# Expert blocks ordered by token tile, and the first 16 tiles of the next layer loaded and summed beside the last blocks

### What does this kernel compute?

```python
x = x + _L0_xattn_ref(_layernorm(x), ctx_1024)      # (32,128,256); scores masked by tril, no softmax
x = x + _L0_ffn_ref(_layernorm(x), w12, w3, gate_w) # 8 experts, top 2 of 8 for each token
x = x + _L1_xattn_ref(_layernorm(x), ctx_1024, ctx_1024, mask)  # softmax attention in each of 32 tiles
x = x + _L1_ffn_ref(_layernorm(x), w1, b1, w2, b2)  # ternary weights, activations rounded to 8 bits
# in _L0_ffn_ref:
topk_scores, topk_idx = jax.lax.top_k(scores, 2)
topk_probs = jax.nn.softmax(topk_scores, axis=-1)
h1, h2 = split(einsum('btd,ehd->bteh', x, w12))
expert_out = einsum('bteh,edh->bted', silu(h1) * h2, w3)
y = sum(total_probs[..., None] * expert_out, axis=-2)
```

### What was edited?

1. The second table (`late_tables`) lays out blocks 32 to 70 in two groups: first those of every expert that hold rows of tiles 0 to 19, then the others. All rows of tiles 0 to 19 are then in blocks 0 to 47.
2. Outputs of blocks 48 and up are kept in tiles 16 to 31 of `x_rows`, so that tiles 0 to 15 are free for layer 1.
3. Beside blocks 54 to 69 VectorE sums the two rows of tiles 0 to 15 and takes their moments; SyncE issues the loads ahead of blocks 56, 58, 63 and 67; GpSimd takes the norms of tiles 0 to 7 after handing out block 64; ScalarE makes the first query tile ahead of its last block output.
4. Layer 1 has no wait for `steps_done` except before the loads of tiles 16 to 31. Its context tiles wait only for the last weight copy (`held`).
5. Tiles 20 to 31 are routed as one route, beside the blocks; their rows are normalised and scattered beside blocks 11 to 22 (before: 2 to 7 and 13 to 18).

```diff
+EARLY = 16
+KEPT = 48
+ROWS_AT, SUMS_AT, NORMS_AT = (56, 58, 63, 67), 54, 64
...
-        batch_step = {1: 1, 2: 6, 3: 10, 4: 16, 5: 22, 6: 28}
+        batch_step = {1: 1, 2: 6, 3: 10, 4: 16, 5: 22}
-        late_z = {(t - 18 if t < 26 else t - 13): t for t in range(SOON, T)}
-        ROUTES = ((0, 4), (4, 8), (8, 14), (14, 20), (20, 26), (26, 32))
+        late_z = {t - 9: t for t in range(SOON, T)}
+        ROUTES = ((0, 4), (4, 8), (8, 14), (14, 20), (20, 32))
+        def kept_at(j):
+            return j % T if j < KEPT else EARLY + j % (T - EARLY)
...
+                if j == ROWS_AT[0]:
+                    for n in range(KEPT - HANDED, KEPT):
+                        sp.wait_ge(handed[n % HANDED], moved(n))
+                if j in ROWS_AT:
+                    beside["rows"](sp, ROWS_AT.index(j))
...
             for j in range(NB):
                 hand_out(j)
+                if j == NORMS_AT:
+                    beside["norms"](pool)
...
+            beside["q"](act)
             keep_y(NB - 1, (NB - 1) % 2)
...
+            def late_tables():
+                ...
+                ch.post(v.tensor_tensor(halves(length), ends_of[:, 1:3, :], ends_of[:, 0:2, :], ALU.subtract))
...
-                    table = block_tables(True)
+                    table = late_tables()
...
+                if SUMS_AT <= j < SUMS_AT + EARLY:
+                    beside["sum"](dve, j - SUMS_AT)
...
+        def load_own(sp, g):
+            sp.dma_start(X1[:, Q * g:Q * g + Q, :], by_token[:, 0, Q * g:Q * g + Q, :]).then_inc(x_in[g], 16)
+        def load_second(sp, g):
+            home = early_rows[g % 2] if Q * g < EARLY else rows[:, Q * g - EARLY:Q * g - EARLY + Q, :]
+            if Q * g < EARLY:
+                after(sp, x2_own, Q * (g - 1))
+            sp.dma_start(home, by_token[:, 1, Q * g:Q * g + Q, :]).then_inc(r_in[g % (RB // Q)], 16)
+        def early_quad(sp, g):
+            load_own(sp, g)
+            load_second(sp, g)
+        def early_sum(dve, t):
+            sum_own(dve, t)
+            if t:
+                moments_x(dve, t - 1)
+            if t == EARLY - 1:
+                moments_x(dve, t)
+        def first_q(act):
+            act.wait_ge(held, NB)
+            make_q(act, 0, 0)
...
-                sp.wait_ge(steps_done, 1)
-                load_x(0)
-                load_rows(0)
-                load(0)
-                load_x(1)
-                load_rows(1)
...
+                sp.wait_ge(held, NB)
+                for t in range(0, R, 2):
+                    load(t)
                 sp.dma_start(b1c[:, :], b1.rearrange("(p c) -> p c", c=F // P)).then_inc(b1_moved, 16)
...
+                sp.wait_ge(steps_done, 1)
+                for g in range(EARLY // Q, NQ - 1):
+                    load_x(g)
+                    load_rows(g)
...
             def tensor(pe):
-                pe.wait_ge(steps_done, 1)
...
             def vector(dve):
-                dve.wait_ge(steps_done, 1)
...
-                for t0 in (0, Q):
-                    for t in range(t0, t0 + Q):
-                        sum_own(t)
-                    for t in range(t0, t0 + Q):
-                        moments_x(t)
-                    if t0 == 0:
-                        first_norms()
-                        b1_parts()
```

More of the change, by code:

```diff
@@ L16 @@
 from contextlib import ExitStack
+from functools import partial
 from itertools import islice
@@ L860, in spread_of @@
             n = NB - NB1 if again else NB1
-            home = work if again else s
-            return home[:, E * T:E * T + 6 * n].rearrange("p (c j) -> p c j", c=6)
+            home = work[:, 2 * E * T:] if again else s[:, E * T:]
+            return home[:, 0:6 * n].rearrange("p (c j) -> p c j", c=6)
         def vector(dve):
@@ L1018, in low_w, with route_work @@
                                        op0=ALU.mult, op1=ALU.subtract).then_inc(w_low, 1)
+            def route_work(r):
+                if r == LAST:
+                    return [late_work[:, k, :, :] for k in range(4)]
+                return [a1, a2, a3, a4]
             def choose(r):
+                a1, a2, _, _ = route_work(r)
                 t0, t1 = ROUTES[r]
@@ L1098, in tell_tails, with block_tables @@
                 v.tensor_copy(tail_row[:, :], next_row[:, len(ROUTES) % 2, :]).then_inc(tables, 1)
[L1100 to L1109, removed]
+            def block_tables():
+                n = NB1
+                ends = next_row[:, SOON_ROUTES % 2, :]
+                over = s[:, 0:E * T].rearrange("p (e t) -> p e t", e=E)
+                small = s[:, E * T + 6 * n:E * T + 6 * n + 4 * E + 2]
                 n_e, bend, key, lead, found = (small[:, 0:E], small[:, E:2 * E], small[:, 2 * E:3 * E],
@@ L1117, in block_tables @@
                 every = g[:, 0:7 * E * E].rearrange("p (k c e) -> p k c e", k=E, c=7)
[L1118 to L1127, removed]
+                spread = spread_of(False)
+                ch = Chain(dve, tables, 0)
+                dve.wait_ge(put, PUT * SOON_ROUTES)
+                ch.post(v.scalar_tensor_tensor(out=n_e, in0=ends, scalar=float(P - 1), in1=exp_base[:, 0:E],
+                                               op0=ALU.subtract, op1=ALU.subtract))
                 yield
@@ L1135, in block_tables @@
                 yield
[L1136 to L1173, removed]
@@ new lines, in block_tables @@
+                ch.join()
+                ch.post(v.scalar_tensor_tensor(out=key, in0=nblk, scalar=float(E), in1=rev_e[:, :],
+                                               op0=ALU.mult, op1=ALU.add))
+                yield
+                ch.join()
+                ch.post(v.tensor_tensor(square, key.unsqueeze(1).broadcast_to([P, E, E]),
+                                        key.unsqueeze(2).broadcast_to([P, E, E]), ALU.is_gt))
+                yield
+                ch.join()
+                ch.post(v.tensor_reduce(bend, square, AX_X, ALU.add))
@@ L1195, in block_tables @@
                                                op0=ALU.mult, op1=ALU.add))
[L1196 to L1198 removed]
+                ch.post(v.tensor_tensor(hot, exp_e[:, 0:E + 1], found.broadcast_to([P, E + 1]), ALU.is_equal))
+                ch.post(v.tensor_tensor(taken, taken, blocks, ALU.min))
                 yield
@@ L1221, in block_tables, with halves @@
                 ch.post(v.tensor_copy(blk_scale[:, :, cols], wide[:, 3:6, :]))
-                assert start + ch.n == (TABLE2 if again else TABLE1), (start, ch.n)
+            def late_tables():
+                n = NB - NB1
+                K = 2 * E
+                over = work[:, 0:K * T].rearrange("p (k e t) -> p k e t", k=2, e=E)
+                spread = spread_of(True)
+                home = work[:, K * T + 6 * n:4 * (D + E)]
+                counts = home[:, 0:K].rearrange("p (k e) -> p k e", k=2)
+                ended = home[:, K:2 * K].rearrange("p (k e) -> p k e", k=2)
+                length, bend = home[:, 2 * K:3 * K], home[:, 3 * K:4 * K]
+                hot, lead = home[:, 4 * K:5 * K + 1], home[:, 6 * K:7 * K + 1]
+                found, led = home[:, 8 * K:8 * K + 1], home[:, 8 * K + 1:8 * K + 2]
+                one_hot, moved_on = home[:, 9 * K:9 * K + E + 1], home[:, 10 * K:11 * K + 1]
+                ranks = work[:, 0:2 * E * E].rearrange("p (k r e) -> p k r e", k=2, r=E)
+                hots = a3[:, :, :].rearrange("p a e -> p (a e)")[:, 0:6 * (E + 1)].rearrange("p (c k) -> p c k", c=6)
+                def halves(a):
+                    return a[:, 0:K].rearrange("p (k e) -> p k e", k=2)
+                ch = Chain(dve, tables, TABLE1 + 1)
+                dve.wait_ge(put, PUT * len(ROUTES))
+                ch.post(v.tensor_tensor(counts, next_row[:, :, :], exp_base[:, 0:E].unsqueeze(1).broadcast_to([P, 2, E]),
+                                        ALU.subtract))
+                yield
+                for k in range(2):
+                    ch.join()
+                    ch.post(v.tensor_tensor(over[:, k, :, :], counts[:, k, :].unsqueeze(2).broadcast_to([P, E, T]),
+                                            edge_t[:, :].unsqueeze(1).broadcast_to([P, E, T]), ALU.is_gt))
+                    yield
+                    ch.join()
+                    ch.post(v.tensor_reduce(ended[:, k, :], over[:, k, :, :], AX_X, ALU.add))
+                    yield
+                for k in range(2):
+                    ch.join()
+                    ch.post(v.tensor_tensor(ranks[:, k, :, :], hot_rank[:, :, :],
+                                            ended[:, k, :].unsqueeze(1).broadcast_to([P, E, E]), ALU.mult))
+                    yield
+                    ch.join()
+                    ch.post(v.tensor_reduce(ends_of[:, 1 + k, :], ranks[:, k, :, :], AX_X, ALU.add))
+                    yield
+                ch.join()
+                ch.post(v.tensor_tensor(halves(length), ends_of[:, 1:3, :], ends_of[:, 0:2, :], ALU.subtract))
+                yield
+                ch.join()
```

(87 more changed lines are left out.)

203 lines of the change are left out of this document (80 added, 123 removed).

### What did one profiled run look like?

How to read it: one execution, slowest core, us unless ns; L and a number is a source line. 1 busy time by engine, 2 the same in 40 slices (tenths; PEclk the granted TensorE clock), 3 DMA queues, 4 the chain that set the end, 5 groups by cost and what they waited for, 6 DMA issues and landing times.

```text
span 633.7 us, 17617 instructions
## 1 busy us (share of the span) xinstructions
PE 547.5 (86%) x5888; PEld 469.6 (74%) x5888; DVE 485.1 (77%) x1378; ACT 377.8 (60%) x690; POOL 329.0 (52%) x558
## 2 busy tenths in 40 slices
PE   5898875798898999999999999924777776999996
PEld 5787764788797899999999999913666543666665
DVE  5898879789788888767676666517777487999986
ACT  2378964356766654444444444414659948999994
POOL 2045554005403778888634334343556277978655
PEclk9856665799999999999999999975999999999999
DMA  8999851566552469898655555658674300011112
GB/s 316 359 369 417 308 170 53 151 162 185 177 137 63 143 98 97 100 102 101 92 69 69 69 70 68 110 128 313 228 281 127 99 1 1 26 43 43 43 42 76
DMA packets 88956, 87.21 MB, mean 138 GB/s; under 512 B 54179, under 2 KB 73507, under 8 KB 87846
## 3 DMA queue, kind: packets, MB, share of 16 engines
q1 hardware_dynamic: 75574, 68.26, 35.7%
q0 software_dynamic: 13296, 17.83, 17.7%
HBM read 44.35 MB, written 32.41 MB: 121 GB/s over the span
## 4 chain that ended last, share of the span: by engine, by line
PE 55%; DVE 17%; issue 9%; DMA 7%; ACT 7%; SPq 2%; POOL 2%; DVEq 1%; ACTq 0%; POOLq 0%
PE banks L790 20%; PE banks L803 10%; PE banks L1901 4%; PE banks L1877 4%; PE banks L744 2%; DMA expert_rows_in<-rows_of_tokens 2%; PE banks L723 2%; DMA w_slots<-in_w 2%; PE banks L733 2%; PE banks L1880 2%; DVE hidden_T L1240 2%; PE banks L1891 2%; PE banks L1810 1%; DMA z_parts<-in_ctx_rows 1%; PE banks L1817 1%
## 5 line engine op out<-in xcount | busy, mean ns | idle before, releaser
L790 PE MATMUL banks<-z_turned,w_of_block 128*128 128x128 f16 x3408 | 203.9, 221 | 2.9 <-DVE w_of_block L1232 2.4
L790 PEld LDWEIGHTS banks<-z_turned,w_of_block 128*128 128x128 f16 x3408 | 197.9, 98 | 6.2 <-DVE w_of_block L1232 3.1
L589 POOL DMA_INDIRECT rows_of_tokens<-x_rows,row_tokens x71 | 119.7, 1685 | 79.0 <-ACT x_rows L668 53.4
L581 POOL DMA_INDIRECT z_rows<-z_parts,places_in_regions x64 | 74.9, 1170 | 142.5 <-DVE z_parts L1008 95.1
L659 ACT ACTIVATE hidden_T_high<-hidden_T 128x512 f16<-128x512 f32 x71 | 44.8, 631 | 130.6 <-PE banks L803 81.7
L803 PE MATMUL banks<-w_slots,hidden_T_high 128*128 x568 | 99.5, 273 | 10.2 <-DVE w_of_block L1232 9.8
L1240 DVE SCALAR_TENSOR_TENSOR hidden_T<-banks,blk_scales,silu_T 128x512 f32<-128x512 f32 x71 | 53.2, 749 | 68.0 <-PE banks L790 53.8
L1232 DVE COPY w_of_block<-w_slots 128x4096 f16 x71 | 86.8, 1223 | 2.0 <-issue 0.8
L803 PE MATMUL banks<-w_slots,hidden_T_low 128*128 x284 | 77.5, 273 | 0.0
L803 PEld LDWEIGHTS banks<-w_slots,hidden_T_high 128*128 128x128 f16 x568 | 52.6, 98 | 19.5 <-issue 14.7
L652 ACT ACTIVATE silu_T<-banks,blk_scales 128x512 f32<-128x512 f32 x71 | 48.4, 682 | 19.1 <-PE banks L790 19.1
(11 more groups left out here) (299 smaller groups left out, 1113.5 us busy)
## 6 DMA issues: line engine op xcount, KB each, us to landing
w_of_block<-in_ctx_and_x_turned SPq DMA_DIRECT2D x16, 512.0 KB, 6.4
w_slots<-in_w SPq DMA_DIRECT2D x8, 1024.0 KB, 9.5
x_rows<-in_x SPq DMA_DIRECT2D x8, 512.0 KB, 8.3
w_slots<-in_w SPq DMA_DIRECT2D x8, 512.0 KB, 11.2
rows_of_tokens<-x_rows SPq DMA_DIRECT2D x8, 512.0 KB, 4.1
rows_of_tokens<-zero_rows SPq DMA_DIRECT2D x8, 512.0 KB
z_parts<-in_ctx_rows SPq DMA_DIRECT2D x16, 256.0 KB, 3.7
x_rows<-rows_of_tokens SPq DMA_DIRECT2D x8, 512.0 KB, 8.6
```

The costliest lines, as they stand in the source:

```text
L581: pool.indirect_dma_start(z_rows[:, :], bass.IndirectOffsetOnAxis(ap=put_at[:, t, k:k + 1], axis=0), zp[:, t % ZP, :], None).then_inc(scat ...
L589: pool.indirect_dma_start(token_rows[:, :], bass.IndirectOffsetOnAxis(ap=dest[:, j:j + 1], axis=0), X1[:, j % T, :], None, compute_op=ALU. ...
L790: mm = pe.matmul(up_bank(j, half)[:, hc * P:(hc + 1) * P], win[:, u, wp, c, at:at + P], zturn[:, j % ZB, k, :], start=(n == 0), stop=(n == ...
```

### How long did it take before?

| | |
|---|---|
| median of 3 runs | 633.19 us |
| the profiled execution's own time | 635.4 us |
| its span in the trace | 633.7 us |
| TensorE busy | 547.5 us (86%) |
| VectorE busy | 485.1 us (77%) |
| ScalarE busy | 377.8 us (60%) |
| GpSimd busy | 329.0 us (52%) |
| matmuls of the first expert stage (L790) | 203.9 us, 3408 instructions |
| chain that ended last | PE 55%, DVE 17%, issue 9%, DMA 7%, ACT 7% |

### What did the forecast say?

The prediction took the layer boundary, where nothing overlaps and TensorE waits 27 us, as the main loss: 24 (boundary) + 3 (loads) + 3 - 2 (first stage) = 28 us, so 633.2 - 28 = 605 us, range 597 to 616.

### Did it help?

New time over old: 0.9694, so faster.

| | before | after |
|---|---|---|
| median | 633.6 us (4 runs, 631.81 to 634.34) | 614.65 us (4 runs, 611.75 to 617.84) |
| ratio of the times | | 0.9694, 95% interval 0.9657 to 0.973 |
| the profiled execution: time, span | 635.4, 633.7 us | 611.75, 610.0 us |
| last block output copied | 416.32 us | 413.98 us |
| scores of attention tile 0 / 3 / 8 | 435.88 / 443.43 / 452.52 us | 415.55 / 421.09 / 436.83 us |

The kernel is 3.1% faster: 18.95 us by the medians. The traced execution after was the shortest of its four, and the one before, 635.4 us, was longer than all four in the table, so the traces are 23.7 us apart and overstate the change.

A forecast was written before the change was run, and what follows sets the result against it.

The forecast's parts named there:

- The boundary: Between last block output and attention: of 27 us without overlap, attention starting about 3 us after that output saves 24 us.
- The loads behind the boundary: Attention's waits for second rows (7.85 us) and context: half the rows already in place, tiles 16 to 31 queued; 3 us saved net.
- The first stage: One route and one batch of norms fewer on VectorE saves 3 us; that work returning beside early blocks costs 2 us.
- The sums beside the blocks: Beside the last blocks VectorE has 13 us to spare in ten blocks; a sum with moments needs under 1 us each: free.
- The way to the other side: SyncE stands at block 56 on hand-outs, late scatters hold block 32; TensorE pauses some 32 us, 637 us; chance of slower 0.03.

### Why was the prediction right, and which terms were off?

The main cause of the outcome is the overlap at the layer boundary. With block order, buffers and routes of the change but tiles 0 to 15 loaded, summed and normalised only after the last hand-out, the kernel took 632.94 us; with the overlap it took 613.19 us on the same chip. The difference is 19.75 us; the whole change measured 18.95 us by the first medians. Direction and mechanism held. The range held by little: 597 to 616 us for a measured 614.65, with 5 of the changed kernel's 15 times above 616. The sum of 28 us was 9 us too large. Three terms account for 6.3 us of that in the traces: 24 + 3 + 1 forecast, 20.0 + 1.7 + 0 measured.

- **The boundary, forecast 24 us, measured 20.0.** The forecast took the step of the chain at 443.18 us as the start of attention, 27 us behind the last block output at 416.32, and let the new start, 3 us behind that output, stand against it. That step was tile 4's query: tile 0's scores stood at 435.88 us, tile 3's at 443.43. Like against like, from the last output to tile 3's scores it was 27.1 us and is 7.1 us (413.98 to 421.09). The first tiles start at once, 1.6 us after the last output, but need 5.5 us for the first three steps, among them a table load of 1.28 us on ScalarE. Measured at tile 0 the gain is 18.0 us (19.6 us to 1.6); the other 2.0 us come by tile 3, where TensorE before ran its first three tiles at half clock (score rows of 1.06 us for 0.61) and then stood 1.73 us for tile 4's query. The term was mis-sized because a start of 3 us was set against a later tile's row.
- **The loads behind the boundary, forecast 3 us, measured 1.7.** From tile 3 to tile 31 it took 67.0 us and takes 65.3. The forecast named the cause: rows of tiles 16 to 31 stand ahead of the context of tile 8. The context takes 10.46 us to land, and tile 8 comes 15.7 us after tile 3, where five tiles at 1.7 us would be 8.5. Two waits are in that stretch, 3.53 us of VectorE for the rows of tile 16 and 3.31 us of TensorE for the context. Each of three edits alone gained nothing: the weights ahead of the last hand-out 613.88 us, half of the context ahead 614.31 us, the sum of tile 16 two tiles later 615.72 us. Context rows between the token rows cost 5.3 us: tile 8 came earlier, but SyncE, which issues in order, then stood on attention outputs and issued the last token rows 11.5 us later, and the wait moved to tile 14. With the weights ahead as well that loss was gone (613.06 us). All four together took 609.93 us against 614.29 on the same chip, 4.4 us less. So no single load was the cause. How much of the 4.4 us is owed to the 3 MB moved ahead is not shown, since they were not moved without the change of order and the later sum.
- **The first stage, forecast 3 us off and 2 us back, measured nothing.** The routes as one, done alone on the kernel before, gave a ratio of 1.0004 (0.9974 to 1.0034). Its trace has the mechanism with the forecast's sizes almost exactly, 2.85 us earlier at the first weight copy, and 2.2 us of that lost by the last block output. A net of under 1 us is below what twelve runs resolve. The forecast took what is lost from the pace of VectorE beside the early blocks; the loss lies there, by block 24, and that VectorE is its cause was only argued.
- **The sums beside the blocks cost nothing: right.** The forecast gave a sum with its moments under 1 us a block. VectorE has 33.18 us of work in 40 where it had 26.57, 0.7 us for each of some ten blocks, and from block 24's output to the last one it takes 177.61 us in both traces. TensorE limited there with 13 us to spare for VectorE, and the spare time was used.
- **The way to the other side did not come about.** It was a stop at block 56, for hand-outs, and one at block 32, for late scatters, of 32 us in all. SyncE's wait for the hand-outs ahead of block 56 is 0.8 us in the trace, and the 177.61 us from block 24's output to the last, the same before and after, leave room for neither.

What remains: these terms make 21.7 us, and the medians give 19 to 20. The spans of the two traces differ by more, 23.7 us, because the last output comes 2.3 us earlier in the trace after. That is hardly the change's doing: the first scatter of token rows stands at 34.46 us in one trace of the changed kernel, at 35.01 in another and at 36.36 in the trace of before, and what follows is shifted with it. Variants with the changed kernel's first stage untouched have it anywhere from 34.44 to 36.56 us, so it varies by 2 us without any edit there. On the other side, 5 of 15 times of the changed kernel lie at 617.6 to 617.8 us, where the others lie between 611.6 and 615.5, and no trace of such an execution was taken; what makes them longer is open. The nearest evidence is the variant with the sum of tile 16 later, alone, which waited 6.76 us in one piece at tile 8: its granted clock was 0.81 in the next window, though TensorE was busy throughout, and tiles 8 to 16 took 16.0 us where they take 14.1.

### What carries over to other kernels?

Before a gap is priced from a chain of waits, find out which tile its last row belongs to, and measure the same tile on both sides; a chain re-enters an engine where it last waited, not where it first ran. The overlap beside the blocks cost nothing here: the engine that took it had room (13 us in 40), and the limiting engine's own rows stayed as they were. Judge an overlap by that engine's pace, block for block. When work starts earlier than its data, count the bytes that all consumers want in the first microseconds, and look at when each load is issued, too: an engine that issues in order takes the waits along when a load is moved up, and here every row load behind them came up to 11.5 us later. Moving one load alone gained nothing; moving all of them, and one sum with them, gained 4.4 us.

### What did the runs show of the hardware?

A hand-out of 128 rows by indirect DMA, issued by GpSimd, landed in 3.75 us with 76 GB/s in the window 410 to 420 us. In the two traces of the kernel that issues 3 MB of plain loads on SyncE just before, with 281 GB/s in that window, it landed in 7.13 and 6.86 us; with 2 MB ahead (260 GB/s) in 4.67 us, and with 1 MB ahead (162 GB/s) in 3.81. The Trainium skill, "DMA: Bandwidth & Descriptors", section "Issuing engines are not separate DMA queues", says that DMAs of all engines run on the same 16 DMA engines and interleave; these numbers agree. So loads moved into the idle-looking time before a last, awaited transfer are not free: the version with 3 MB ahead was 4.4 us shorter in all, although its last hand-out took 3.4 us longer.

Pauses of TensorE of a few microseconds were followed by a lower granted clock. In the first trace of the changed kernel, with waits of 3.5 us (VectorE) and 3.3 us (TensorE), the windows from 430 and from 440 us had clocks of 0.91 and 1.00; with one wait of 6.76 us, TensorE busy 3.12 us of 10, they had 0.85 and 0.81, and with one of 6.54 us in another variant the window from 450 us had 0.73. That one long pause costs more than two short ones does not follow: the variant with the weights ahead had two, of 2.84 and 3.38 us, and clocks of 0.84 and 0.90, and its tiles 8 to 16 took 15.3 us where the changed kernel's first trace has 14.1.
